# Earlier places for the next sequence's expert addition, statistics and root in a Mamba mixing stage

**Profile.** One profiled execution on the slowest core, in us unless ns is written; L12 is line 12 of the kernel. 1 busy time (PEld: TensorE's weight loads), 2 busy tenths in 40 slices (PEclk: granted clock), 3 DMA queues, 4 the chain that ended last, 5 costly groups with the idle time before them and its releaser, 6 DMA issues. The chain is left out here.

```text
span 2026.9 us, 22043 instructions
## 1 busy us (share of the span) xinstructions
PE 1669.0 (82%) x6616; PEld 747.4 (37%) x6616; DVE 1511.9 (75%) x2254; ACT 998.1 (49%) x1524; POOL 892.4 (44%) x662
## 2 busy tenths in 40 slices
PE   7388999999999999999987678687886869878465
PEld 7252534536253443526233123233332323323032
DVE  6446474564646466454658999999999999999998
ACT  3115435252533435253565756656575665657542
POOL 2710000000000000000349787978788887877863
PEclk9988989899898989999879677898877788887666
DMA  5573451536364351626234232433424233341520
GB/s 192 197 117 106 78 147 43 89 108 104 105 93 131 58 121 66 105 98 107 88 110 168 104 116 95 129 118 119 145 84 157 95 125 109 119 147 54 166 94 11
DMA packets 103331, 223.83 MB, mean 110 GB/s; under 512 B 12913, under 2 KB 65266, under 8 KB 99554
## 3 DMA queue, kind: packets, MB, share of 16 engines
q1 hardware_dynamic: 100194, 214.70, 38.2%
q0 software_dynamic: 3072, 8.37, 1.3%
HBM read 169.57 MB, written 53.48 MB: 110 GB/s over the span
## 5 line engine op out<-in xcount | busy, mean ns | idle before, releaser
L1325 POOL TENSOR_TENSOR work<-rep,bc 128x1024 f32<-128x1024 f32 x256 | 596.4, 2355 | 152.8 <-PE ps L1657 144.3
L1554 DVE TENSOR_TENSOR_SCAN ps<-ps,work 128x512 f32<-128x512 f32 x512 | 624.0, 1219 | 14.1 <-POOL work L1325 8.3
L1447 ACT ACTIVATE ps<-rep,a_neg 128x512 f32<-128x512 f32 x512 | 344.9, 688 | 294.2 <-DVE work L1560 292.2
L832 DVE TENSOR_REDUCE m<-ps 128x1 f32<-128x512 f32 x512 | 328.1, 685 | 164.0 <-PE ps L967 160.4
L719 ACT ACTIVATE prob<-ps 128x1024 f32<-128x1024 f32 x256 | 257.5, 1021 | 233.2 <-PE ps L991 231.4
L1560 DVE TENSOR_TENSOR work<-ps,bc 128x512 f32<-128x512 f32 x512 | 344.2, 672 | 0.0
L637 POOL TENSOR_TENSOR m_parts<-m,nil 128x16 bf16<-128x16 f32 x32 | 7.0, 220 | 590.0 <-DVE m L832 590.0
L1632 PE MATMUL ps<-xn_sb,front_w 128*128 128x512 f32 (+1 forms) x448 | 214.4, 632 | 33.3 <-ACT xn_sb L1381 33.3
L1657 PE MATMUL ps<-work,pick 128*32 128x512 f32 x1024 | 163.5, 717 | 83.5 <-DVE work L1560 83.5
L967 PE MATMUL ps<-k_st,q_st 96*128 96x512 bf16 x512 | 202.3, 439 | 35.6 <-DVE m L832 25.4
L991 PE MATMUL ps<-q_st,k_st 99*128 99x512 bf16 x512 | 166.5, 423 | 0.9 <-DVE e_rest L808 0.4
(11 more groups left out here) (206 smaller groups left out, 2004.2 us busy)
## 6 DMA issues: line engine op xcount, KB each, us to landing
rep<-rep_rows SPq DMA_DIRECT2D x128, 512.0 KB, 6.3
front_w<-in_w SPq DMA_DIRECT2D x32, 1024.0 KB, 8.5
bc<-bc_rows SPq DMA_DIRECT2D x32, 512.0 KB, 4.7
rep_rows<-inputs SPq DMA_DIRECT2D x32, 512.0 KB, 5.4
qk_parts<-parts SPq DMA_DIRECT2D x96, 128.0 KB
q_st<-qk_parts SPq DMA_DIRECT2D x96, 128.0 KB, 10.1
k_st<-qk_parts SPq DMA_DIRECT2D x96, 128.0 KB, 11.5
dispatch<-zeros SPq DMA_DIRECT2D x4, 1280.0 KB, 10.6
```

Source lines behind the costliest of these rows:

```text
L832: nc.vector.tensor_reduce(m[:, g % 2, qt, 2 * pair + i:2 * pair + i + 1], ps[:, S0 + i, :], AX.X, ALU.max).then_inc(s_reduced, 1)
L1325: nc.gpsimd.tensor_tensor(work[:, n % WS, :, :], rep[:, g % RS, 2 * h:2 * h + 2, 1, :], bc[:, k, 0, :].unsqueeze(1).broadcast_to([P, 2, SE ...
L1447: nc.scalar.activation(state(m), rep[:, g % RS, 2 * h + i, 0, :], ACT.Exp, scale=a_neg[:, c, 2 * h + i, k:k + 1]).then_inc(decay_ready, 1)
L1554: nc.vector.tensor_tensor_scan(state(m), state(m), work[:, n % WS, i, :], 0.0, ALU.mult, ALU.add).then_inc(state_ready, 1)
```

**Old kernel.**

| what | value |
|---|---|
| median of 3 runs | 2026.22 us (2023.09 to 2027.42) |
| profiled execution, its own time | 2028.68 us |
| its span in the profile | 2026.9 us |
| VectorE (DVE) busy | 1511.9 us, 75% |
| TensorE (PE) busy | 1669.0 us, 82% |
| ScalarE (ACT) busy | 998.1 us, 49% |
| GpSimd (POOL) busy | 892.4 us, 44% |
| scans L1554 | 512 of 1219 ns |
| drives L1325 | 256 of 2355 ns |

**Computes.**

```python
x = L0_attn_x
xn = _layernorm(x, axis=-1)
x = x + _L0_attn_ref(xn, ...) + _L0_ffn_ref(xn, ...)       # attention and 16 experts
xn = _layernorm(x, axis=-1)
x = x + _L1_attn_ref(xn, ...) + _L1_ffn_ref(xn, ...)       # Mamba, and x quantised @ weight.T + bias
...
def _layernorm(x, axis=-1, eps=1e-05):
    m = jnp.mean(x, axis=axis, keepdims=True)
    v = jnp.var(x, axis=axis, keepdims=True)
    return (x - m) / jnp.sqrt(v + eps)
...
# Mamba: 512 inner channels x 16 states, a scan over the tokens
h = da * h + dbu
y = jnp.einsum('bdn,bn->bd', h, c)
```

**Change tried.** Four places in the tables move. For sequence f, counted in the pieces of the sequence before it: ScalarE weighs the experts' rows behind piece 17 (was 21), GpSimd adds them behind its piece 24 (was 26) and takes the root behind 27 (was 31), VectorE takes the statistics in its pieces 21 and 22 (was 24 and 25). The four scaled inputs of the running sequence go from GpSimd's pieces 25 to 28 to 26 to 29. No instruction is added or removed.

```diff
-ACT_AT = {"weigh": -11, "normalise": -3, "turned": (0, 0), "x": (4, 6, 8, 10), "round": 5, "silu_u": 11, "quant": (12, 12), "rows": 14,
+ACT_AT = {"weigh": -15, "normalise": -3, "turned": (0, 0), "x": (4, 6, 8, 10), "round": 5, "silu_u": 11, "quant": (12, 12), "rows": 14,
           "dt": (16, 16, 18, 18), "softplus": 20, "z": (26, 27, 29, 30), "silu_z": 31}
-DVE_AT = {"max": 0, "statistics": -8}
-POOL_AT = {"gather": -16, "add": -6, "root": -1, "down": 7, "up": 10, "input": 25}
+DVE_AT = {"max": 0, "statistics": -11}
+POOL_AT = {"gather": -16, "add": -8, "root": -5, "down": 7, "up": 10, "input": 26}
```

**Predicted.** VectorE was taken to set the mix stage's pace, so only its waits could be returned: 6 us at the statistics plus 4 us at decays, 10 us in all, giving 2016 us, 0.5% faster, between 2010 and 2023.

**Effect.** About level: a run takes 0.48% less time than it did.

The changed kernel takes 2016.88 us (median of 8 runs, 2013.29 to 2019.71) against 2026.16 us for the kernel before (8 runs): a ratio of 0.9952, 95% interval 0.9944 to 0.9961. It is faster by 0.48%, 9.3 us. The profiled execution took 2016.76 us with a span of 2015.0 us; busy times are those of before within 3 us on every engine.

The account below looks back on a forecast made before the run.

Parts of the forecast that it names:

- The addition behind the first drive: Mix stage: GpSimd's addition follows piece 24's drive; the statistics wait about 1.0 instead of 2.2 us, returning 6 us over five sequences.
- The root: Mix stage: root some 14 us earlier, ScalarE's 3.5 us wait before normalising goes; 4 of 5.8 us decay waits returned.
- the drives behind them lose nothing: GpSimd, mix stage: scaled inputs end about 5 us later, yet a lead of 2 us or more stays; no loss.
- The other side: ScalarE's 1.7 us weighing delays copies for TensorE's projection and piece 24's drive; kernel about 2032 us; chance of slower 0.06.

**Why the forecast of 2016 us came true, and where its sum was off.**

**The main cause: VectorE's waits for what GpSimd makes, at the statistics directly and at the scans by way of ScalarE.** The forecast said that VectorE sets the pace of the mix stage and that only its waits can be given back. That is what happened: its work is unchanged, and the stage went from 943.5 to 933.8 us because 7.4 us ahead of the statistics and 7.0 us ahead of the scans went. The kernel went from 2026.16 to 2016.88 us (ratio 0.9952, 0.9944 to 0.9961).

**The addition behind the first drive: right, somewhat under.** The forecast put the addition of the experts' rows right behind GpSimd's drive of piece 24 and left 1.0 us of the 2.2 us wait in each of five sequences, a gain of 6 us. (It read two drives ahead of the old addition; there were three, pieces 24, 25 and 26, which changes nothing in its sum.) The waits measured 0.2 to 1.3 us in four sequences and none in the fifth, 3.7 us instead of 11.0.

**The root: right in mechanism, too small.** The forecast took back 4 of 5.8 us of waits for decays, because ScalarE would no longer wait for the root before it normalises. ScalarE's wait went from 3.1 to 3.5 us in a sequence to none, and the spacings ahead of the scans fell by 7.0 us, 5.8 of them listed as waits. With the root alone put back behind piece 31 ScalarE waited 5.5 us for it, VectorE waited 16.7 us for decays, and the kernel took 2032.5 us, against 2025.2 for the kernel before in the same set of runs. The root alone moved early, with the addition left late, was not run, so what it gives by itself is open. So the two moves are no independent terms of a sum: an earlier addition brings VectorE forward against GpSimd, and without the earlier root it meets the late root harder than before.

**The step that failed: "the drives behind them lose nothing".** The forecast found that GpSimd would keep a lead over the scans and concluded that the later scaled inputs cost nothing. The lead over the scans did hold: behind the stage's first scan, which waits 8.3 us in both kernels, no scan waited for a drive. But 5.1 us were lost in VectorE's multiplication of 32 block maxima, a tensor_scalar that took 0.18 us before and 1.2 us in five sequences after. VectorE came 2.7 to 3.4 us earlier against the first drives of the next sequence and issued it while one was still running; it ended within 0.05 us of that drive's end. Taken out of the changed kernel it left a reciprocal in its place, which ran beside a drive at its usual 0.35 us, and the stage became 10.5 us shorter; taken out of the kernel before it shortened the stage by 0.5 us. As a tensor_tensor with two inputs in SBUF it took 1.2 us again. By the Trainium skill, SBUF — State Buffer, section Who interferes with whom, VectorE and GpSimd share a pair of SBUF ports that is locked for a whole instruction, and a VectorE operation needs it if it runs in a two-port mode, which a tensor_scalar can, or if it has two inputs in SBUF and the GpSimd operation reads SBUF, as a drive does. The traces agree with that in both forms, 1.2 us and 1.2 us, and in VectorE's multiplications with one input in PSUM and one in SBUF, which kept 0.63 to 0.68 us throughout. Which mode the tensor_scalar ran in no trace here shows; that it waits for the drive is shown, and that the ports are the reason rests on the Trainium skill.

**Why the collision arose.** In its new order GpSimd had nothing to do for 1.44 us ahead of the drive of piece 26, since TensorE had not freed the buffers, and from there it worked with no idle time above 0.5 us into the next sequence (1506.8 to 1549.1 us in the timeline shown). With the scaled inputs put back to pieces 25 to 28 an input filled that gap, the multiplication took 0.18 us again, and the kernel took 2011.8 us, 0.9923 of the kernel before (0.9907 to 0.994). So 5 to 7 us of the possible gain (5.1 by the medians, 6.6 in the stage) were given away by moving the inputs, the part of the change that the forecast took for free. The late inputs alone did not make the collision: with the root put back and the inputs still late the same 1.44 us stood idle, but VectorE fell back at the decays, and the multiplication took 0.18 us.

**The other side, not seen.** The forecast feared that the weighing in front of ScalarE's copies would delay TensorE's projection by 1.7 us. In the changed kernel the drive of piece 24 began 2.2 us ahead of VectorE's scan of piece 21 (1498.37 to 1500.61), and before 2.5 us ahead of it (1504.91 to 1507.40), so it lost 0.3 us and not 1.7. With the weighing alone moved in the kernel before, the stage took 943.2 us against 943.5 and the waits kept their size.

**The sum.** Forecast: 6 + 4 = 10 us. Measured in the stage: 7.4 + 7.0 + 0.4 - 5.1 = 9.7 us. Two gains were put too small, by 1.4 and 3.0 us, and a loss of 5.1 us was missing; these nearly cancelled. The two gains came where the forecast put them and for its reasons; that the total came within 1 us of it is luck.

**What to carry to other kernels.**

When the engine that sets the pace stalls less, the engines beside it can fall back against it, as GpSimd did here by 2.7 to 3.4 us, so check not only whether its inputs still come in time but also what will now run at the same moment. A loss of this kind stands as busy time and not as a wait: compare the mean duration of every small operation by its form in both traces. And move producer steps of one chain together, since an early first half can make the wait for a late second half worse (here 2032.5 us with only the first half early, against 2025.2 us with neither, and 2016.9 us with both).

**What the runs showed of the hardware that was not expected.**

A VectorE tensor_scalar on 32 elements a partition took 0.18 us with GpSimd idle, and in the changed kernel 1.2 us when a GpSimd tensor_tensor was under way, ending within 0.05 us of that operation's end; at the first sequence it took 1.9 us in both kernels. A tensor_tensor with both inputs in SBUF did the same. A reciprocal and a reduction with one input in SBUF, and reads and scans with an input in PSUM, were not slowed by running drives (0.35, 1.19, 0.67 and 1.22 us). The drives themselves kept their mean length (2355 ns before, 2358 ns after).
